# Attention on one core: query chunks projected in stacks and spread by DMA, negated maxima written into score banks by ScalarE

## The diff under test

Four things change at once. First, from the second chunk of 512 queries on, a projection piece no longer holds one head: pieces "n0" and "n1" hold the latent part of two heads each, "rl" and "rh" the lower and upper rotary halves of all four. VectorE splits "n0" and "n1" in high and low parts and multiplies "rl" and "rh" with cosines and sines, GpSimd combines them, and DMAs of the SyncE queue then copy the rows to their places in the query tiles. Second, for query tiles 4 to 7 of groups 1 to 4 the negated maxima are multiplied with ones once for each query tile (piece "n") and copied by ScalarE to SBUF; for each unit ScalarE then copies them into the score bank, and the unit's products add to what is there, without the product of ones. Third, three banks are for scores and one for outputs. Fourth, eight probability tiles instead of six. The steps at which the pieces stand are changed as well.

```diff
-NS, NM, NO, NP_, NTR, NSW = 2, 4, 2, 6, 4, 2
-HI_DELAY = 4
+NS, NM, NO, NP_, NTR, NSW = 3, 4, 1, 8, 4, 2
+SCORE_BANKS, SIDE_BANK, OUT_BANK = (0, 1, 6), 2, 7
+STACKED = ("n0", "n1", "rl", "rh")
...
+def seeded(g, qt):
+
+    return g > 0 and qt in SEEDED
+
...
+    stacked_first = (("rl", 0, 10), ("rh", 0, 13), ("n0", 0, 16), ("n1", 0, 19),
+                     ("rl", 1, 22), ("rh", 1, 25), ("n0", 1, 28), ("n1", 1, 31))
+    stacked_then = (("rl", 0, 3), ("rh", 0, 5), ("n0", 0, 8), ("n1", 0, 12),
+                    ("rl", 1, 18), ("rh", 1, 20), ("n0", 1, 24), ("n1", 1, 29))
...
+        if g > 0:
+            for qt, at in zip(SEEDED, (5, 10, 15, 23)):
+                put(g * NU + at, "n", g, qt)
...
+            for kind, c, at in stacked_then if g else stacked_first:
+                put(g * NU + at, kind, g + 1, c)
...
+        def out_bank(i): return OUT_BANK
...
+            def move_pair(g, c, kind):
+
+                which = ("n0", "n1").index(kind)
+                part = slice(c * CH, (c + 1) * CH)
+                sp.wait_ge(n_hi_done, 2 * chunk(g, c) + which + 1)
+                for half in range(2):
+                    sp.dma_start(q_hi[g % 2][0:KVL, 2 * which + half, part].bitcast(F32),
+                                 n_hi[half * KVL:(half + 1) * KVL, :].bitcast(F32)).then_inc(n_hi_out, 16)
+                sp.wait_ge(side_free, dve_pieces(SEQ[kind, g, c]))
+                for half in range(2):
+                    sp.dma_start(q_lo[g % 2][0:KVL, 2 * which + half, part].bitcast(F32),
+                                 n_lo[half * KVL:(half + 1) * KVL, :].bitcast(F32)).then_inc(n_lo_out, 16)
+
+            def move_turned(g, c, q, tiles, ready, out):
+
+                part = slice(c * CH, (c + 1) * CH)
+                sp.wait_ge(ready, 2 * chunk(g, c) + 2)
+                for n, tile in enumerate(tiles):
+                    for j in range(HG):
+                        sp.dma_start(q[g % 2][KVL + n * HALF:KVL + (n + 1) * HALF, j, part].bitcast(F32),
+                                     turned[j * HALF:(j + 1) * HALF, tile, :]).then_inc(out, 16)
...
+            def combine(g, c):
+
+                k = chunk(g, c)
+                pool.wait_ge(*front[0])
+                pool.wait_ge(side_free, dve_pieces(SEQ["rh", g, c]))
+                for n, (to, of, how) in enumerate(((0, 1, ALU.subtract), (2, 3, ALU.add))):
+                    pool.wait_ge(*front[0])
+                    nc.gpsimd.tensor_tensor(turned[:, to, :], turned[:, to, :], turned[:, of, :], how).then_inc(pair_done, 1)
+                    in_turn(pair_done, 2 * k + n + 1)
+
+            def remainder(g, c):
+
+                k = chunk(g, c)
+                for n, (to, of) in enumerate(((0, 1), (2, 3))):
+                    pool.wait_ge(*front[0])
+                    pool.wait_ge(r_hi_done, 2 * k + n + 1)
+                    nc.gpsimd.tensor_tensor(turned[:, to, :].bitcast(F32R), turned[:, to, :], turned[:, of, :],
+                                            ALU.subtract).then_inc(r_lo_done, 1)
+                    in_turn(r_lo_done, 2 * k + n + 1)
...
-            def swap(g, i):
-
-                seq = SEQ["q", g, i]
-                act.wait_ge(side_free, dve_pieces(seq))
-                act.wait_ge(q_sum, g * NPJ + i + 1)
-                lo, mid = KVL, KVL + HALF
-                nc.scalar.activation(swapped[lo:mid, i % NSW, :], side_bank(seq)[mid:DK, :], ACT.Copy)
-                nc.scalar.activation(swapped[mid:DK, i % NSW, :], side_bank(seq)[lo:mid, :], ACT.Copy).then_inc(swap_done, 1)
-
-            def round_q(g, i):
-                j, c = PROJ[i]
-                act.wait_ge(q_sum, NSW + g * NPJ + i + 1)
-                nc.scalar.activation(q_hi[g % 2][:, j, c * CH:(c + 1) * CH], q_full[:, i % NTR, :],
-                                     ACT.Copy).then_inc(q_hi_done, 1)
+            def round_first(i):
+                act.wait_ge(q_sum, NSW + i + 1)
+                nc.scalar.activation(q_hi[0][:, i, 0:CH], q_full[:, i % NTR, :], ACT.Copy).then_inc(q_hi_done, 1)
+
+            def round_turned(g, c):
+
+                for n, (to, of) in enumerate(((1, 0), (3, 2))):
+                    act.wait_ge(pair_done, 2 * chunk(g, c) + n + 1)
+                    nc.scalar.activation(turned[:, to, :].bitcast(F32R), turned[:, of, :], ACT.Copy).then_inc(r_hi_done, 1)
...
+                elif kind == "n":
+                    dst, src = shift[:, i, :, :], b.rearrange("p (h n) -> p h n", h=HG)
...
+            def seed(n):
+
+                g, u = divmod(n, NU)
+                qt, kt = UNITS[u]
+                act.wait_ge(exp_done, n + 1)
+                if kt == 0:
+                    act.wait_ge(side_taken, act_pieces(SEQ["n", g, qt]))
+                nc.scalar.activation(score_bank(u), shift[:, qt, :, :], ACT.Copy).then_inc(seeded_act, 1)
...
+                for n in (s + 4, s + 5):
+                    g, u = divmod(n, NU)
+                    if 0 < g < NG and seeded(g, UNITS[u][0]) and (n == s + 4) == (UNITS[u][1] == 0) and not on_vector(u):
+                        seed(n)
...
+            def stacked(b, kind, g, c):
+
+                pe.wait_ge(w_lo, g + 2)
+                if g == 0 and kind == "n0":
+                    pe.wait_ge(qc_lo_ready, c + 1)
+                first = {"n0": 0, "n1": P, "rl": 2 * P, "rh": 3 * P}[kind]
+                wh, wl = (w[:, (0 if g in (2, 4) else 1), first:first + P] for w in (wst_hi, wst_lo))
+                return three(b, wh, wl, slice(c * CH, (c + 1) * CH))
...
+                elif kind == "n":
+                    pe.wait_ge(shift_done, shifts_up_to(g, i))
+                    last = nc.tensor.matmul(b, ones_r[:, :], shift[:, i, :, :], start=True, stop=True)
...
+                elif seeded(g, qt):
+                    pe.wait_ge(seeded_act, seeds(n, False))
...
-                nc.tensor.matmul(b, k_hi[:, keys], hi[:, :, part], start=True, stop=False)
+                nc.tensor.matmul(b, k_hi[:, keys], hi[:, :, part], start=not seeded(g, qt), stop=False,
+                                 skip_group_check=seeded(g, qt))
+                nc.tensor.matmul(b, k_hi[:, keys], lo[:, :, part], start=False, stop=False,
+                                 skip_group_check=seeded(g, qt))
+                masked = kt == qt
+                last = nc.tensor.matmul(b, k_lo[:, keys], hi[:, :, part], start=False,
+                                        stop=seeded(g, qt) and not masked, skip_group_check=seeded(g, qt))
+                if not seeded(g, qt):
+                    last = nc.tensor.matmul(b, ones_r[:, :], shift[:, qt, :, :], start=False, stop=not masked)
+                if masked:
                     last = nc.tensor.matmul(b, ident_bf[:, :], mask_kq[:, :].unsqueeze(1).broadcast_to([P, HG, P]),
-                                            start=False, stop=True)
+                                            start=False, stop=True, skip_group_check=seeded(g, qt))
                 last.then_inc(score_ready, 1)
...
+            def pair(b, kind, g, c):
+
+                n = 2 * chunk(g, c) + ("n0", "n1").index(kind)
+                if n == 0:
+                    dve.wait_ge(q_sum, NSW + HG)
                 else:
-                    last.then_inc(side_free, 1)
+                    dve.wait_ge(n_hi_out, 32 * n)
+                    dve.wait_ge(n_lo_out, 32 * n)
+                V.tensor_copy(n_hi, b[:, :]).then_inc(n_hi_done, 1)
+                dve.wait_ge(n_hi_done, n + 1)
+                V.tensor_tensor(n_lo, b[:, :], n_hi.bitcast(F32), ALU.subtract).then_inc(side_free, 1)
+
+            def turn(b, kind, g, c):
+
+                k = chunk(g, c)
+                if kind == "rl":
+                    if k == 0:
+                        dve.wait_ge(q_lo_done, NTR + HG)
+                        dve.wait_ge(in_cos, 16)
+                        dve.wait_ge(in_sin, 16)
+                    else:
+                        dve.wait_ge(r_hi_out, 128 * k)
+                        dve.wait_ge(r_lo_out, 128 * k)
+                part = slice(c * CH, (c + 1) * CH)
+                with_cos, with_sin = (0, 3) if kind == "rl" else (2, 1)
+                V.tensor_tensor(turned[:, with_cos, :], b[:, :], tab_cos[:, part], ALU.mult)
+                V.tensor_tensor(turned[:, with_sin, :], b[:, :], tab_sin[:, part], ALU.mult).then_inc(side_free, 1)
```

More of the change, by code:

```diff
@@ L81, in tile_end, with on_vector, seeds @@
     return kind == "m" and (i + 1 == len(ROWMAX) or ROWMAX[i + 1][0] != ROWMAX[i][0])
+def seeded(g, qt):
+    return g > 0 and qt in SEEDED
+def on_vector(u):
+    return False
+def seeds(n, diagonal):
+    found = [m for m in range(n + 1) if seeded(m // NU, UNITS[m % NU][0]) and on_vector(m % NU) == diagonal]
+    return len(found)
 def maxima_of(qt):
@@ L109, in plan @@
         put(at, "m", 0, i)
-    for i in range(HG):
-        put(i - 1, "q", 0, HG + i)
+    for at, kind in enumerate(("n0", "rl", "rh", "n1")):
+        put(at - 1, kind, 0, 1)
     for g in range(NG):
```

(107 more changed lines are left out.)

134 lines of the change are left out of this document (61 added, 73 removed).

## The computation

```python
q = (q_c @ w_q_b).reshape(B, S, N_HEADS, QK_DIM).transpose(0, 2, 1, 3)
q_nope, q_rope = (q[..., :NOPE], q[..., NOPE:])
...
q_rope = q_rope * cos + _rotate_half(q_rope) * sin
...
scores = jnp.einsum('bhqd,bhkd->bhqk', q, k) * scale
scores = jnp.where(causal, scores, jnp.finfo(scores.dtype).min)
attn = jax.nn.softmax(scores, axis=-1)
out = jnp.einsum('bhqk,bhkd->bhqd', attn, v)
...
x = x + ga * _L0_attn_ref(...)
h = _layernorm(x, axis=-1) * (1 + cb) + sb
x = x + gb * _L0_ffn_ref(h, L0_ffn_weight, L0_ffn_bias)
```

## Baseline

| what | value |
|---|---|
| median of three runs | 438.49 us |
| the profiled execution, its own time | 439.51 us |
| span of the profiled execution | 437.7 us |
| mean granted TensorE clock | 0.971 |
| PE (TensorE) busy | 398.2 us (91%) |
| DVE (VectorE) busy | 352.8 us (81%) |
| ACT (ScalarE) busy | 237.3 us (54%) |
| POOL (GpSimd) busy | 191.3 us (44%) |

### Profiler output for the unedited kernel

How to read it: one execution, slowest core, us unless ns; L and a number is a source line. 1 busy time by engine, 2 the same in 40 slices (tenths; PEclk the granted TensorE clock), 3 DMA queues, 4 the chain that set the end, 5 groups by cost and what they waited for, 6 DMA issues and landing times.

```text
span 437.7 us, 9547 instructions
## 1 busy us (share of the span) xinstructions
PE 398.2 (91%) x3546; PEld 298.9 (68%) x3546; DVE 352.8 (81%) x816; ACT 237.3 (54%) x515; POOL 191.3 (44%) x156
## 2 busy tenths in 40 slices
PE   2987998999999999999999999999999999999713
PEld 2865875767777777777677777767776777777501
DVE  4577786878797898977888996898997788885677
ACT  1345444567785675766575767476767233343150
POOL 2256134046774599755275616266528011111202
PEclk9998999999999999999999999999999999999955
DMA  8960000000000000000000000000000200000002
GB/s 263 262 223 1 1 0 2 1 2 0 2 2 1 1 0 3 1 1 1 1 2 1 1 2 2 1 1 2 1 1 1 97 2 1 1 0 2 1 0 96
DMA packets 6463, 10.85 MB, mean 25 GB/s; under 512 B 657, under 2 KB 4338, under 8 KB 6418
## 3 DMA queue, kind: packets, MB, share of 16 engines
q1 hardware_dynamic: 5986, 9.66, 7.3%
q10 hardware_dynamic: 432, 0.59, 0.4%
HBM read 9.20 MB, written 1.05 MB: 23 GB/s over the span
## 4 chain that ended last, share of the span: by engine, by line
PE 75%; DVE 12%; issue 6%; ACT 4%; DMA 1%; POOL 1%; ACTq 0%; DVEq 0%; POOLq 0%
PE ps L959 10%; PE ps L836 10%; PE ps L931 9%; PE ps L934 8%; PE ps L932 8%; PE ps L933 8%; PE ps L847 4%; PE ps L969 4%; PE ps L815 2%; PE ps L936 2%; PE ps L817 2%; PE ps L816 2%; DVE rec L1258 2%; DVE row_part L1189 2%; DMA wmod<-in_wmod_dram 1%
## 5 line engine op out<-in xcount | busy, mean ns | idle before, releaser
L679 ACT ACTIVATE probs<-ps 128x512 f32<-128x512 f32 x180 | 106.7, 595 | 150.1 <-PE ps L934 111.2
L480 POOL TENSOR_TENSOR swapped<-swapped,tab_sin 64x512 f32<-64x512 f32 x32 | 41.7, 1304 | 112.0 <-ACT swapped L633 111.8
L1186 DVE CUSTOM_DVE_ANT_0 ps<-ps,mask 128x128 f32<-128x128 f32 (+3 forms) x160 | 77.8, 495 | 13.7 <-PE ps L836 12.5
L836 PE MATMUL ps<-k_hi,q_hi 128*128 128x512 f32 (+2 forms) x240 | 81.9, 391 | 3.4 <-ACT swapped L633 1.6
L931 PE MATMUL ps<-q_hi,k_hi 128*128 128x512 f32 x180 | 77.6, 431 | 0.0
L934 PE MATMUL ps<-shift,ones_r 128*128 128x512 f32 x180 | 71.3, 396 | 0.0
L933 PE MATMUL ps<-q_hi,k_lo 128*128 128x512 f32 x180 | 71.1, 395 | 0.0
L932 PE MATMUL ps<-q_lo,k_hi 128*128 128x512 f32 x180 | 71.1, 395 | 0.0
L1250 DVE TENSOR_TENSOR added<-added,probs 128x512 f32<-128x512 f32 x70 | 68.9, 985 | 1.1 <-DVE added L1250 0.5
L483 POOL TENSOR_TENSOR q_full<-q_full,swapped 64x512 f32<-64x512 f32 x40 | 57.0, 1426 | 28.2 <-DVE swapped L1156 20.3
L1258 DVE RECIPROCAL rec<-ps 128x128 f32<-128x128 f32 x40 | 38.2, 956 | 27.6 <-PE ps L969 27.1
(11 more groups left out here) (164 smaller groups left out, 537.9 us busy)
## 6 DMA issues: line engine op xcount, KB each, us to landing
wqT<-in_wqT_dram SPq DMA_DIRECT2D x5, 288.0 KB, 11.9
x<-in_x_dram SPq DMA_DIRECT2D x2, 512.0 KB, 5.5
x<-in_x_dram SPq DMA_DIRECT2D x1, 1024.0 KB, 5.2
out_dram<-oT SPq DMA_DIRECT2D x4, 256.0 KB, 2.3
wkT<-in_wkT_dram SPq DMA_DIRECT2D x5, 192.0 KB, 12.2
wo<-in_wo_dram SPq DMA_DIRECT2D x1, 640.0 KB, 16.3
wmod<-in_wmod_dram ACTq DMA_DIRECT2D x1, 512.0 KB, 6.5
wgate<-in_wgate_dram SPq DMA_DIRECT2D x1, 512.0 KB, 14.4
```

Source lines behind the costliest of these rows:

```text
L679: nc.scalar.activation(probs[:, u % NP_, :], score_bank(u), ACT.Exp, scale=SCALE).then_inc(exp_done, 1)
L836: return nc.tensor.matmul(b[:, 0:wide], q_hi[g % 2][:, j, qt * P:(qt + 1) * P], k_hi[:, k0:k0 + wide], start=True, stop=True)
L1186: last = V.tensor_tensor_reduce(b[:, 0:w], b[:, 0:w], mask[:, CH - w:], 1.0, LOWEST, ALU.add, ALU.max, accum_out=dst)
```

## Timing with the edit

Run time went up by 7.9%.

The changed kernel takes 475.72 us (median of four) against 441.08 us for the kernel before, measured beside it: a ratio of 1.079, with a 95% interval of 1.068 to 1.091. The change makes the kernel slower by 8%, about 35 us.

What follows compares the result with a forecast made beforehand. TensorE was taken as the bound, VectorE close behind; savings less added costs cut a group from 67.5 to about 64.5 us, so four groups gave 438.5 - 12 = 426.5 us. Predicted 427 us, range 416 to 441 us.

Steps and rivals of the forecast that it cites:

- the forecast's price: On TensorE, a product with ones follows the one before it at 0.24 us, so each one dropped saves that.
- TensorE bounds the stretch, and 88 products fewer save 21 us: 75 us from 165 us on: TensorE busy 73.77 us; 88 fewer products at 0.24 us save 21 us, 5.3 a group.
- The projections cost the same: TensorE's projections: the number of projection products stays as it was, so no cost was added.
- Sixteen products come back as pieces: On TensorE, 104 of 180 products with ones go and 16 are added as pieces, leaving 88 fewer.
- VectorE at 59 to 61 us a group, with the additions at some 700 ns: VectorE's 57.6 us a group gains 5.5 for eight operations; additions, 985 ns against some 700 without company, give back 3 to 4.
- ScalarE gains 6 us a group: ScalarE gains 30 copies of about 0.6 us and loses 20, about 6 us, staying under TensorE and VectorE.
- One output bank costs 1 to 2 us a group: Next tile's first values wait for a 0.96 us reciprocal and a multiplication: 1 to 2 us a group, worst at short tiles.
- The group of 64.5 us in the sum: A group of 36 units falls from 67.5 to about 64.5 us, 3 us for each of four groups.
- The prediction's strongest way to the other side: VectorE falls behind, normalisations reach the single output bank late, TensorE waits 3 us a group beyond its saving: 450 us.

Runs made afterwards that it cites:

- the second issuing queue: Changed kernel with low rotated parts' DMAs issued from GpSimd, and ScalarE's negated maxima ahead of the rounding: 472.27 us, ratio 1.074; queue without that swap: 483.45 us.

## Review

### Why the prediction was wrong

**What made the kernel slower is the stacking with its moves by DMA.** Leaving the moves of eight of nine chunks out took the changed kernel from 475.7 to 454.6 us, 21 of the 35 us that it lies above the kernel before; the first chunk's move, still in that kernel, stops TensorE for another 4.3 us. With everything of the change but the maxima written into score banks the kernel took 472.2 us, 29 us over the kernel before it, and the banks by themselves changed nothing (438.8 against 440.4 us). The mechanism is in the trace: 24 issues of 0.62 us a chunk on one queue, 2.0 to 2.4 us to landing, a single pair of staging tiles, so that VectorE stops before its cast (12.7 us in five stops, the longest 5.8) and TensorE behind it.

**The second cause is the piece of the negated maxima for tile 7.** It made TensorE stand 4.9 us in three of the groups, with a low clock behind each gap (0.50 over the next 5 us twice, 0.73 the third time). Without that piece, tile 7 having its product with ones back, the kernel took 470.6 us instead of 475.7, and 450.3 instead of 454.6 where the moves were out as well: 4 to 5 us net, and at most an estimated 11 to 12 gross, if each of the 28 products given back costs its full 0.24 us. The wait is one for ScalarE: tile 7's maxima are ready 1.37 us before TensorE comes to the piece, and negating them takes 1.27 us, but ScalarE has other work ahead of it. With the negated maxima made ahead of the rounding the gaps were 2.5 us and the kernel took 467.5 us; what was left of a gap went to the next group's negated maxima, a copy and an exponential, still ahead on ScalarE.

**And the products saved did not come back as time.** With tiles 4 to 6 written by ScalarE, 60 products fewer, the kernel took 470.6 us, with no tile 472.2: 1.6 us, within the noise, where the forecast's price gives 14.

Point by point:

- *TensorE bounds the stretch, and 88 products fewer save 21 us.* The count was right (180 became 76, plus 16 pieces), and a product does start every 0.24 us. The step that failed is the next one: a saving of work was taken as a saving of time, although the change put new waits on the bounding engine, for the moves, for tile 7's negated maxima and for the copies into the score banks (1.6 us once a group where tile 7 has its product with ones back). Between 90 and 390 us TensorE's idle time rose from 4.9 to 37.5 us.
- *The projections cost the same.* True of TensorE's products; the sum had no term at all for the moves, neither the issues, nor the landing, nor the one staging pair. This is the omission that cost most, 21 us and more.
- *Sixteen products come back as pieces.* They were priced at 0.24 us each. One in four, tile 7's, cost its wait: it wants the maxima three steps sooner than the scores did.
- *VectorE at 59 to 61 us a group, with the additions at some 700 ns.* Nearly right: the additions fell from 985 to 754 ns, and VectorE's busy time hardly changed (354.4 against 352.8 us). But VectorE never became the limit; it stood waiting, 55.2 us busy of 75 at the worst.
- *ScalarE gains 6 us a group.* It gained 16.5 us in all, and at 54% busy it bounded nothing. What stood ahead of tile 7's negated maxima in its program did.
- *One output bank costs 1 to 2 us a group*, and in the worst case 450 us through late normalisations. Refuted: with three score banks and one output bank put into the kernel before, and nothing else, it took 438.8 us against 440.4. (The group of 64.5 us in the sum is also a little more than the 63.2 to 64.2 us that its own terms give.)

The prediction's strongest way to the other side thus named the wrong wait, though a slower kernel of this kind, stops on TensorE beyond what it saves, is what came.

Open: with only the first chunk moved and tile 7 back to its products with ones the kernel still took 450.3 us against 442.8, though it has 60 products (14 us) fewer than the kernel before. The traces of the two say where most of these 21 to 22 us lie, though no run takes them out one by one. From 60 to 90 us TensorE is idle for 6.6 us against 1.8, 4.3 us of it for the first chunk's move and 2.4 us for maxima that come late, and from 70 to 90 us the clock is at 0.66 and 0.83 where it was 1.00, another 5 us. From 90 to 390 us TensorE is idle for 14.3 us against 4.9, in gaps of 1.3 to 1.6 us once or twice in each group and smaller ones, before a side bank that VectorE holds and before a copy into a score bank. Not tested either: a second pair of staging tiles, the eight probability tiles, and the new steps of the pieces.

### What to carry to other kernels

Where an engine is 98% busy, list for each piece that a change puts in its program what that piece waits for, and how many steps sooner than before it wants it; an early wait on the bounding engine cost 5 us a group where the work it saved was under 2 us. Look also at what stands ahead of the awaited operation on its own engine: ScalarE was busy 54% of the time and still late by its order. Price a move by DMA as issues times the time of one issue on its queue, plus the landing, and compare that with the distance between two uses of the staging tile. And count a gap on TensorE twice when the trace shows a low clock behind it: once for itself, once for that.

### What the runs showed of the hardware

- The granted clock fell behind gaps of TensorE, but their length alone does not say when. Behind the gaps of 4.9 us it was 0.50 over the next 5 us twice and 0.73 the third time. With the negated maxima made ahead of the rounding the gaps were 2.49 us, and it stayed at 1.00 behind two of them and fell behind the third (0.78 and 0.88 in two stretches of 5 us). With the second issuing queue as well, it fell behind all three gaps of 2.48 us. In the changed kernel it was 0.66 for 5 us behind a gap of 2.05 us, which one of 1.28 us had preceded by 5 us.
- Summed over stretches of 5 us from 60 to 430 us, the time lost to the lower clock is 17 us in the changed kernel, 12 with the shorter gaps, 7 in the one with no maxima written into score banks, and 7 in the kernel before, there all from 415 us on, where TensorE was nearly idle.
- A DMA between SBUF tiles took 0.62 us of SyncE's queue for 64 KB as for 128 KB. From GpSimd an issue took 0.51 us (72 issues, 35.9 us busy).
- VectorE's additions of 128x512 took 985 ns with GpSimd busy 44% of the span and 754 ns with it busy 20%.
